# Attention context of two heads computed together in three fp32r passes, with its transposes moved beside the 64-channel queries

### Which function is being tuned?

```python
q_hk  = layernorm(x) @ Wq.T                       # 16 heads of 128
q_big = rope(einsum('bshk,hkq->bshq', q_hk, w_kc_q))   # 384 channels
kv_r  = rope(kv_c)
q_r   = einsum('bshq,hqr->bhsr', q_big, W_qr)     # 64 channels
k_r   = einsum('bld,hdr->bhlr', kv_r, W_kr)
attn  = softmax(einsum('bhsr,bhlr->bhsl', q_r, k_r))
ctx_c = einsum('bhsl,bld->bhsd', attn, kv_r)      # the step the change acts on
x = x + einsum('bhsd,hkd->bhsk', ctx_c, w_kc_kv) @ Wo.T
x = x + moe(layernorm(x))                         # bf16 experts
```

### What was edited?

The context of both heads is computed at once for each batch: `kv` and the transposed probabilities are split in high and low fp32r parts, and three passes of 256 columns go into half a score bank (`ps_s`), two batches to a bank, where the fp32 product of each head went into `ps_tc` before. VectorE gets the subtraction for the low part of the transposed probabilities (two of 128x512 a slot) and of `kv` (one a group). GpSimd scales the probabilities of both heads; ScalarE scaled those of one head before. `ps_tc`, renamed `ps_rows`, no longer holds the context. On TensorE the output products move up by one place, the transposes of the probabilities stand right ahead of the 64-channel queries, and the whole context right behind these, ahead of the second expansion.

```diff
-            def scale_odd(t):
-                pool.wait_ge(inv_ready, 2 * (t.n - 2) + 2)
...
+            def scale_probs(t, side):
+                pool.wait_ge(inv_ready, 2 * (t.n - 2) + side + 1)
...
-                nc.scalar.activation(probs_t[:, side], ps_s[side][:, :].rearrange("p (b s) -> p b s", b=GB),
-                                     ACT.Copy).then_inc(pt_ready, 1)
...
+                nc.scalar.activation(pt_hi[:, :, side], ps_s[side][:, :].rearrange("p (b s) -> p b s", b=GB),
+                                     ACT.Copy).then_inc(pt_hi_done, 1)
...
+            def rest_of_probs_t(t, side):
+                dve.wait_ge(pt_hi_done, 2 * (t.n - 2) + side + 1)
+                nc.vector.tensor_tensor(pt_lo[:, :, side], ps_s[side][:, :].rearrange("p (b s) -> p b s", b=GB),
+                                        pt_hi[:, :, side].bitcast(fp32), ALU.subtract).then_inc(pt_lo_done, 1)
...
 def scores(t):
...
-                at_least(pe, pt_ready, 2 * (t.n - 3) + 2)
+                at_least(pe, ctx_lo_done, 2 * (t.n - 3) + 2)
...
-            def mix_context(t, side):
-                if not t.runs(2):
-                    return
+            def mix_context(t):
                 m = t.n - 2
-                pe.wait_ge(pt_ready, 2 * m + side + 1)
-                if side == 0 and t.p == 2:
-                    pe.wait_ge(kv_ready, t.g + 1)
-                at_least(pe, ctx_lo_done, 2 * m + side)
+                pe.wait_ge(pt_lo_done, 2 * m + 2)
+                if t.p == 2:
+                    pe.wait_ge(kv_lo_done, t.g + 1)
                 for b in range(GB):
-                    last = nc.tensor.matmul(ps_tc[:, b * S:(b + 1) * S], kv[:, b], probs_t[:, side, b], start=True, stop=True)
-                last.then_inc(ctx_done, 1)
+                    last = three_passes(ps_s[b // 2][:, b % 2 * 2 * S:(b % 2 + 1) * 2 * S],
+                                        [((kv_hi[:, b], kv_lo[:, b]), (pt_hi[:, b].rearrange("p h s -> p (h s)"),
+                                                                       pt_lo[:, b].rearrange("p h s -> p (h s)")))])
+                    if b % 2:
+                        last.then_inc(ctx_done, 1)
...
                 query(t, 0)
                 out_product(t, 0)
                 scores(t)
+                out_product(t, 1)
                 query(t, 1)
-                out_product(t, 1)
+                out_product(t, 2)
...
                 expand(t, 0)
...
-                out_product(t, 2)
...
                 keys(t)
+                out_product(t, 3)
...
                 if t.runs(2):
                     transpose_probs(t, 0)
                     transpose_probs(t, 1)
...
-                out_product(t, 3)
...
                 if t.runs(2):
...
-                    mix_context(t, 0)
+                    mix_context(t)
                 expand(t, 1)
-                mix_context(t, 1)
```

More of the change, by code:

```diff
@@ L127, in attention_block @@
         kv_turn = sb("kv_turn", [P, GB, DC])
-        kv = sb("kv", [P, GB, DC])
+        kv_hi, kv_lo = sb("kv_hi", [P, GB, DC], fp32r), sb("kv_lo", [P, GB, DC], fp32r)
         kvt_hi, kvt_lo = sb("kvt_hi", [P, GB * P], fp32r), sb("kvt_lo", [P, GB * P], fp32r)
@@ L135, in attention_block @@
         probs = sb("probs", [P, 2, GB, P])
-        probs_t = sb("probs_t", [P, 2, GB, S])
-        ctx_hi, ctx_lo = sb("ctx_hi", [P, 2, GB, S], fp32r), sb("ctx_lo", [P, 2, GB, S], fp32r)
+        pt_hi, pt_lo = sb("pt_hi", [P, GB, 2, S], fp32r), sb("pt_lo", [P, GB, 2, S], fp32r)
+        ctx_hi, ctx_lo = sb("ctx_hi", [P, GB, 2, S], fp32r), sb("ctx_lo", [P, GB, 2, S], fp32r)
         stats = sb("stats", [P, GB, nc.vector.BN_STATS_DIM])
@@ L151, in attention_block @@
         ps_s = [bank("ps_s0"), bank("ps_s1")]
-        ps_tc, ps_out = bank("ps_tc"), bank("ps_out")
+        ps_rows, ps_out = bank("ps_rows"), bank("ps_out")
         consts_loaded, x_loaded, kv_loaded = sem("consts_loaded"), sem("x_loaded"), sem("kv_loaded")
@@ L168, in attention_block @@
         xt_done, xt_hi_done, xt_lo_done = sem("xt_done"), sem("xt_hi_done"), sem("xt_lo_done")
-        kv_part, kv_roped, kvt_done, kvt_hi_done, kvt_lo_done, kv_ready = (
-            sem("kv_part"), sem("kv_roped"), sem("kvt_done"), sem("kvt_hi_done"), sem("kvt_lo_done"), sem("kv_ready"))
+        kv_part, kv_roped, kvt_done, kvt_hi_done, kvt_lo_done, kv_hi_done, kv_lo_done = (
+            sem("kv_part"), sem("kv_roped"), sem("kvt_done"), sem("kvt_hi_done"), sem("kvt_lo_done"), sem("kv_hi_done"), sem("kv_lo_done"))
         q_done, q_hi_done, q_lo_done = sem("q_done"), sem("q_hi_done"), sem("q_lo_done")
@@ L174, in attention_block @@
         s_done, max_ready, exp_done, inv_ready = sem("s_done"), sem("max_ready"), sem("exp_done"), sem("inv_ready")
-        probs_ready = [sem("probs_ready_even"), sem("probs_ready_odd")]
-        pt_done, pt_ready, ctx_done, ctx_hi_done, ctx_lo_done = (
-            sem("pt_done"), sem("pt_ready"), sem("ctx_done"), sem("ctx_hi_done"), sem("ctx_lo_done"))
+        probs_ready = sem("probs_ready")
+        pt_done, pt_hi_done, pt_lo_done, ctx_done, ctx_hi_done, ctx_lo_done = (
+            sem("pt_done"), sem("pt_hi_done"), sem("pt_lo_done"), sem("ctx_done"), sem("ctx_hi_done"), sem("ctx_lo_done"))
         out_done, acc_added = sem("out_done"), sem("acc_added")
@@ L383, in rotate_context @@
                 pool.wait_ge(kv_loaded, 16 * (g + 1))
-                at_least(pool, kv_ready, g)
+                at_least(pool, kv_lo_done, g)
                 nc.gpsimd.tensor_tensor(kv_next[:], kv_raw[:], cos, ALU.mult).then_inc(kv_part, 1)
@@ L403, in add_turned @@
                     nc.gpsimd.tensor_tensor(rot[:, at, j], rot[:, at, j], turned[:, j], ALU.add).then_inc(rot_sum, 1)
-            def scale_odd(t):
-                pool.wait_ge(inv_ready, 2 * (t.n - 2) + 2)
-                nc.gpsimd.tensor_tensor(probs[:, 1], probs[:, 1], inv_sum[:, 1].unsqueeze(2).broadcast_to([P, GB, P]),
-                                        ALU.mult).then_inc(probs_ready[1], 1)
+            def scale_probs(t, side):
+                pool.wait_ge(inv_ready, 2 * (t.n - 2) + side + 1)
+                nc.gpsimd.tensor_tensor(probs[:, side], probs[:, side], inv_sum[:, side].unsqueeze(2).broadcast_to([P, GB, P]),
+                                        ALU.mult).then_inc(probs_ready, 1)
             def slot(t):
@@ L417, in slot @@
                 if t.runs(2):
-                    scale_odd(t)
+                    scale_probs(t, 0)
+                    scale_probs(t, 1)
                 if t.runs(0):
@@ L450, in v_hi @@
                     act.wait_ge(out_done, GB * (pair - 2) + GB)
-                nc.scalar.activation(v_ring[:, pair % 2, side, 0], ps_tc[:], ACT.Copy).then_inc(v_hi_done, 1)
+                nc.scalar.activation(v_ring[:, pair % 2, side, 0], ps_rows[:], ACT.Copy).then_inc(v_hi_done, 1)
             def x_hi(g, b, bank):
@@ L468, in exponentials, with take_ctx @@
                 last.then_inc(exp_done, 1)
[L470 to L474, removed]
             def take_probs_t(t, side):
                 act.wait_ge(pt_done, 2 * (t.n - 2) + side + 1)
-                nc.scalar.activation(probs_t[:, side], ps_s[side][:, :].rearrange("p (b s) -> p b s", b=GB),
-                                     ACT.Copy).then_inc(pt_ready, 1)
-            def take_ctx(t, side):
-                act.wait_ge(ctx_done, 2 * (t.n - 2) + side + 1)
-                nc.scalar.activation(ctx_hi[:, side], ps_tc[:, :].rearrange("p (b s) -> p b s", b=GB),
+                nc.scalar.activation(pt_hi[:, :, side], ps_s[side][:, :].rearrange("p (b s) -> p b s", b=GB),
+                                     ACT.Copy).then_inc(pt_hi_done, 1)
+            def take_ctx(t, half):
+                act.wait_ge(ctx_done, 2 * (t.n - 2) + half + 1)
+                nc.scalar.activation(ctx_hi[:, 2 * half:2 * half + 2].rearrange("p b h s -> p (b h s)"), ps_s[half][:],
                                      ACT.Copy).then_inc(ctx_hi_done, 1)
@@ L489, in slot @@
                     take_q(t, 0)
+                if t.splits(0):
+                    split_hi(p, 3)
                 if t.runs(2):
                     exponentials(t, 0)
-                if t.splits(0):
-                    split_hi(p, 3)
                 if t.runs(0):
                     take_q(t, 1)
+                if t.splits(-1):
+                    split_hi(t.pair(-1), 0)
                 if t.runs(2):
@@ L498, in slot @@
                 if t.takes_rows():
[L499 to L505, removed]
+                    x_hi(t.g + 1, 0, ps_rows)
                 if t.splits(2):
                     v_hi(t, 0)
+                if t.takes_rows():
+                    x_hi(t.g + 1, 1, ps_rows)
                 if t.runs(1):
@@ L513, in slot @@
                     act.wait_ge(kvt_done, t.g + 1)
-                    nc.scalar.activation(kvt_hi[:], ps_tc[:], ACT.Copy).then_inc(kvt_hi_done, 1)
```

(134 more changed lines are left out.)

### Where does the old version spend its time?

The page is one execution under the profiler, slowest core; times in us unless marked ns, Lnnn a source line. Parts: engine busy times, 40 slices in busy tenths (PEclk is TensorE's granted clock), DMA queues, the critical chain, the costliest instruction groups (busy, mean ns, idle before and its releaser), DMA issues. The chain is left out here.

```text
span 3616.9 us, 54584 instructions
## 1 busy us (share of the span) xinstructions
PE 3454.8 (96%) x18080; PEld 2449.3 (68%) x18080; DVE 2499.3 (69%) x4498; ACT 1359.1 (38%) x4073; POOL 1425.6 (39%) x1178
## 2 busy tenths in 40 slices
PE   6999999999999999999999999999999999799999
PEld 4667777777777777777777777777777776344343
DVE  5667776767766776767676767676767766677775
ACT  3443333333333333333333333333333333333333
POOL 5534433343334343434343434333343433233343
PEclk9999999999999999999999999999999999899999
DMA  6444343435353534343444434343535344211121
GB/s 214 159 166 161 120 164 119 166 118 166 114 166 117 166 124 155 128 156 128 150 136 133 148 135 152 123 156 118 166 117 166 123 151 154 83 63 67 64 70 53
DMA packets 155408, 482.62 MB, mean 133 GB/s; under 512 B 14316, under 2 KB 27116, under 8 KB 137988
## 3 DMA queue, kind: packets, MB, share of 16 engines
q1 hardware_dynamic: 155140, 479.06, 39.6%
HBM read 422.38 MB, written 56.62 MB: 132 GB/s over the span
## 5 line engine op out<-in xcount | busy, mean ns | idle before, releaser
L403 POOL TENSOR_TENSOR rot<-rot,turned 128x512 f32<-128x512 f32 x768 | 976.9, 1287 | 1323.1 <-DVE turned L626 698.5
L466 ACT ACTIVATE probs<-ps_s,neg_max 128x128 f32<-128x128 f32 x1024 | 364.3, 382 | 522.2 <-DVE neg_max L595 522.2
L577 DVE TENSOR_TENSOR q_lo<-ps_q,q_hi 128x512 fp32r<-128x512 f32 x256 | 177.1, 692 | 480.1 <-ACT q_hi L461 480.1
L696 PE MATMUL ps_q<-xt_hi,wq_ring 128*128 128x512 f32 x1024 | 428.8, 419 | 37.5 <-issue 32.6
L696 PE MATMUL ps_out<-v_ring,ctx_hi 128*128 128x512 f32 x1024 | 415.0, 405 | 9.6 <-DVE acc L591 5.4
L698 PE MATMUL ps_q<-xt_hi,wq_ring 128*128 128x512 f32 x1024 | 405.9, 396 | 0.0
L697 PE MATMUL ps_q<-xt_lo,wq_ring 128*128 128x512 f32 x1024 | 405.0, 395 | 0.0
L698 PE MATMUL ps_out<-v_ring,ctx_lo 128*128 128x512 f32 x1024 | 401.8, 392 | 0.0
L582 DVE TENSOR_TENSOR ctx_lo<-ps_tc,ctx_hi 128x512 fp32r<-128x512 f32 x256 | 175.8, 687 | 326.0 <-ACT ctx_hi L483 326.0
L697 PE MATMUL ps_out<-v_ring,ctx_hi 128*128 128x512 f32 x1024 | 400.4, 391 | 0.0
L591 DVE TENSOR_TENSOR acc<-ps_out,acc 128x512 f32<-128x512 f32 x512 | 348.8, 681 | 26.4 <-PE ps_out L698 18.8
(11 more groups left out here) (138 smaller groups left out, 6130.2 us busy)
## 6 DMA issues: line engine op xcount, KB each, us to landing
wq_ring<-wq_split SPq DMA_DIRECT2D x240, 512.0 KB, 3.2
v_ring<-v_split SPq DMA_DIRECT2D x120, 1024.0 KB, 4.8
kcq_ring<-kcq_split SPq DMA_DIRECT2D x240, 384.0 KB, 3.1
xn<-x_dram SPq DMA_DIRECT2D x16, 1024.0 KB, 7.4
acc<-x_dram SPq DMA_DIRECT2D x32, 512.0 KB, 3.7
attended<-acc SPq DMA_DIRECT2D x32, 512.0 KB, 3.7
out_dram<-result SPq DMA_DIRECT2D x64, 256.0 KB, 2.0
y_rest<-attended SPq DMA_DIRECT2D x12, 1024.0 KB, 5.6
```

What stands on the lines that cost most here:

```text
L403: nc.gpsimd.tensor_tensor(rot[:, at, j], rot[:, at, j], turned[:, j], ALU.add).then_inc(rot_sum, 1)
L466: last = nc.scalar.activation(probs[:, side, b], ps_s[side][:, b * P:(b + 1) * P], ACT.Exp, bias=neg_max[:, side, b:b + 1], accum_out=row_ ...
L577: nc.vector.tensor_tensor(q_lo[:, side], ps_q[:], q_hi[:, side].bitcast(fp32), ALU.subtract).then_inc(q_lo_done, 1)
L696: nc.tensor.matmul(out, w_hi, x_hi, start=i == 0, stop=False)
```

### What were the times without the change?

| | before |
|---|---|
| time, median of 3 runs | 3617.57 us (3616.89 to 3619.36) |
| profiled execution: its time, its span | 3618.64 us, 3616.9 us |
| TensorE matmul busy | 3454.8 us, 96% of the span |
| TensorE weight load busy | 2449.3 us, 68% |
| VectorE busy | 2499.3 us, 69% |
| ScalarE busy | 1359.1 us, 38% |
| GpSimd busy | 1425.6 us, 39% |
| mean granted TensorE clock | 0.991 |

### What happened to the run time?

Faster: a run takes 2.5% less time than it did.

The changed kernel takes 3525.11 us (median of 4 runs, 3521.76 to 3529.22) against 3617.23 us before (4 runs, 3615.07 to 3619.36) measured with it: a ratio of 0.9746, 95% interval 0.9729 to 0.9763, or 92 us less.

A forecast was written before the change was run, and what follows sets the result against it. TensorE's matmul issue was taken to bound each slot; 1.90 + 0.19 - 1.47 = 0.62 us a slot, 79 us over 128 slots, less some 10 us for new waits, gave 3548 us, range 3522 to 3585 us.

The forecast's parts named there:

- The direction: Whole kernel: chance 0.90 faster, 0.04 the same, 0.06 slower.
- the limit: Attention block: TensorE busy for the whole 22.64 us slot, so only its own work or a new wait moves the time.
- the group ends: Group ends, where VectorE is fullest: some 10 us in all given back for new waits.
- The price of the context: Context in each slot: 1.90 us removed, twelve fp32r passes at 0.115 us plus 0.09 us behind added, 1.47 us.
- The merged step: Transposes directly ahead of the 64-channel queries: two steps between matmul kinds become one, about 0.19 us less a slot.
- The feared way to slower: Context passes step no faster than 0.19 us, 2.37 us together; late low parts add 0.2 us a slot; about 3635 us.

### Why was the prediction right, and by what steps not?

The kernel got faster by 92 us, to 3525 us, inside the predicted range but near its fast end; 3548 us was forecast. The direction and the limit were right: TensorE sets the pace of a slot, and VectorE and GpSimd had room for the moved work (VectorE is busy for 17.64 of 22.21 us in an ordinary slot, and TensorE has no gap there). But the sum holds two wrong sizes whose errors partly cancel: too much was forecast for every slot, and a loss was forecast for the group ends, the last of the eight slots of each group of batches, where most was won. So the limit and the main mechanism of a slot were right, and that the time came inside the range is partly luck.

- **The price of the context, nearly right.** Forecast were 1.38 us for twelve fp32r passes of 256 columns, from the step of 0.23 us of a 512-column pass, and 0.09 us behind them, for 1.90 us before. Measured were 1.52 us and about 0.01 us behind. The passes step by 0.12 us, and the first by 0.22 us, since the step out of the 64-channel queries moved there. With the context alone put back to plain fp32, in the same place, a slot went from 22.22 to 22.58 us, and the kernel took 3548.2 us. That is 0.36 us for the passes, of 0.41 us that a slot won in all. The Trainium skill (FP8 and Floating Point Precision, TensorE Precision Notes) says that true fp32 takes four passes through the array. The trace agrees in time: a plain context matmul of 128 columns takes two instructions of 0.113 us, 0.226 us together, nearly four times the 0.06 us that an fp32r pass takes for 128 of its columns (0.12 us for 256).
- **The merged step, wrong.** Transposes right ahead of the 64-channel queries were to save 0.19 us a slot, one step out of fp32 and one into it. With the transposes alone moved back, ahead of the fourth output product, a slot went from 22.22 to 22.24 us. The step wasn't between fp32r and fp32 only: the transposes take 0.79 us up to an fp32r product and 0.97 us up to the queries, so the cost stays between those two. That run took 3537.0 us for another reason: at the group ends the output product no longer covered a wait for the transposed rows, 18.2 us in all. Together the two terms, context and step, made 0.62 us a slot where 0.41 us came: over the 103 slots between the group ends, the first eight and the last two, 64 us forecast and 42 us found.
- **The group ends, wrong in sign.** Some 10 us were given back for new waits where VectorE is fullest. Instead the 14 group ends between the first eight and the last two slots won 51 us, more than all the other slots. The forecast priced the bank only as a place, and overlooked that taking the context out of the bank of the transposed rows ends two hand-overs. First, the context waited 1.41 us at each group end for the fourth row block to be subtracted out of that bank. With that wait alone put back the kernel took 3536.5 us, and the trace showed the same 18.4 us of it as before the change. Second, the second head's context waited in the same bank for the first head's, and that was the last release ahead of the loop's jump. The first matmul behind a jump starts 4 to 5 us after the last release ahead of it in every kernel run here (3.9 to 5.1 us), so a late release is a long pause. With a wait alone put ahead of the jump, one that holds up no matmul, the kernel took 3543.9 us and the pauses were 32.7 us, against 32.6 us before the change and 23.4 us with it. A long pause costs clock too: behind seven of the twelve jumps before the change the next queries ran partly at the lower granted clock and took some 1.5 us more, with the change behind none.
- **The feared way to slower** was a pass that steps no faster than 0.19 us for its weight load. It steps by 0.12 us, and only one wait for the low parts, 1.6 us, shows in the whole trace. Its price of about 3635 us doesn't come out of its own terms: 2.37 - 1.90 - 0.19 + 0.2 = 0.48 us a slot, over 128 slots 61 us, makes 3679 us.

So the measured outcome has two main causes of about the same size. One is the cheaper context in every slot: the 117 slots between the first eight and the last two won 0.41 us each, 48 us, and 0.36 us of it, 42 us, came back with the plain fp32 context. The other is the freed bank, which won some 45 us more at the 14 group ends, about 10 us of it as clock. With the fp32 context, the wait for the rows and the late release all put back, the kernel took 3599.7 us, so these three account for 75 of the 92 us; in its profiled execution 34 of the 45 us at the group ends were gone. The waits that the shared bank forced were put back, and not the bank itself. The others weren't taken apart: 0.05 us in an ordinary slot, 0.5 to 0.9 us at a group end, and 4.8 us in the last two slots, against 6 us that the first eight slots lost.

### What carries over to other kernels?

Price a change by slot and by the places where slots differ: in an engine that is 96% busy, half of this gain came from 14 slots of 128. When a result moves out of a shared bank, list every hand-over that the bank forced, and ask which of these waits is the last ahead of a loop's jump: it sets the pause behind the jump even where it holds up nothing itself. And a step between two kinds of matmul is saved only if the neighbours follow each other without it, which a trace of those two side by side must show.

### What did the hardware show unexpectedly?

The pause at a jump counts from a release and not from the end of the work: the first matmul behind the jump starts 3.9 to 5.1 us after the last release ahead of it, over the twelve jumps in each of the eight kernels, with the low parts of a merged row taken as half its time each. The Trainium skill (Runtime: NRT & Kernel Launch, Instruction fetch mechanics) says that a taken branch out of the fetched window forces a fetch before execution can go on. That fits a delay that begins when the jump is reached, but no run here shows the fetch itself.

The pause also costs more than its length. Behind seven of the twelve jumps before the change, where TensorE had stood still for 2.5 to 3.0 us, the twelve query passes ran partly at the lower granted clock and took 4.25 to 4.44 us. Behind the other five, with pauses of 2.6 to 2.9 us, the clock stayed at 1.00 and they took 2.83 to 2.86 us, so the length of the pause alone doesn't decide it. With the change, two shorter pauses, of 0.4 to 1.4 us each, cost no clock at any jump. Why the pause came in two parts with the change, and in one with the plain fp32 context (9.6 us in sum), stays open.
